# Softmax attention of two images in two blocks instead of six looped heads, and a selective scan with its side work at other steps

**Profiler page.** How to read it: one execution, slowest core, us unless ns; L and a number is a source line. 1 busy time by engine, 2 the same in 40 slices (tenths; PEclk the granted TensorE clock), 3 DMA queues, 4 the chain that set the end, 5 groups by cost and what they waited for, 6 DMA issues and landing times. The chain is left out here.

```text
span 5905.1 us, 54130 instructions
## 1 busy us (share of the span) xinstructions
PE 4882.1 (83%) x15186; PEld 2726.7 (46%) x15187; DVE 3428.7 (58%) x4954; ACT 2082.3 (35%) x3362; POOL 2321.0 (39%) x2102
## 2 busy tenths in 40 slices
PE   5877888987778886998997876473999899997797
PEld 3333333433333332554555554452555555555575
DVE  2999999999999997693862323574222200002113
ACT  2655666656666563322321111000222212212123
POOL 3888888888888885011120000182000000002102
PEclk7999999999999999999998888586999999995899
DMA  2444344334443342001000001100001000001233
GB/s 97 134 117 149 126 125 129 117 120 135 126 132 123 120 135 83 29 0 52 28 14 16 5 16 42 26 5 7 23 16 44 19 0 2 0 0 41 72 95 75
DMA packets 221102, 383.47 MB, mean 65 GB/s; under 512 B 35036, under 2 KB 208269, under 8 KB 216037
## 3 DMA queue, kind: packets, MB, share of 16 engines
q1 hardware_dynamic: 206868, 367.49, 19.6%
q0 software_dynamic: 7552, 7.81, 0.8%
q10 hardware_dynamic: 6480, 5.90, 0.4%
HBM read 334.99 MB, written 48.71 MB: 65 GB/s over the span
## 5 line engine op out<-in xcount | busy, mean ns | idle before, releaser
L917 POOL TENSOR_TENSOR DBU<-DU,BB 128x461 f32<-128x461 f32 (+1 forms) x1280 | 1371.4, 1085 | 330.6 <-DVE PS L961 320.1
L592 PE MATMUL PS<-G,ident 128*128 128x461 f32 (+1 forms) x2560 | 1158.3, 580 | 390.0 <-DVE G L972 388.0
L961 DVE TENSOR_TENSOR_SCAN PS<-PS,HC,DBU 128x461 f32<-128x461 f32 (+1 forms) x1024 | 1147.9, 1165 | 5.0 <-ACT PS L768 5.0
L768 ACT ACTIVATE PS<-DT,alog 128x461 f32<-128x461 f32 (+1 forms) x1280 | 825.8, 645 | 817.0 <-DVE PS L961 814.7
L592 PEld LDWEIGHTS PS<-G,ident 128*128 128x128 f32 x2560 | 462.1, 194 | 1051.5 <-DVE G L972 801.8
L972 DVE TENSOR_TENSOR G<-PS,CB 128x461 f32<-128x461 f32 (+1 forms) x1280 | 785.8, 623 | 38.7 <-PE PS L592 38.6
L2717 POOL TENSOR_TENSOR xs<-X 128x384 f32 x12 | 11.7, 991 | 829.7 <-issue 527.9
L2686 DVE TENSOR_TENSOR X<-X,PS 128x768 f32 x12 | 11.4, 954 | 553.5 <-PE PS L2653 553.5
L2581 DVE TENSOR_TENSOR Hg<-Hg,GB 128x384 f32<-128x384 f32 x192 | 106.7, 558 | 372.8 <-ACT Hg L2568 372.8
L2642 PE MATMUL PS<-QT,N 128*128 x864 | 310.3, 486 | 4.9 <-ACTq L2659 4.9
L2653 PE MATMUL PS<-AT,XT 128*128 128x384 f32 x864 | 310.5, 487 | 0.0
(11 more groups left out here) (423 smaller groups left out, 7515.8 us busy)
## 6 DMA issues: line engine op xcount, KB each, us to landing
BB<-proj_dram SPq DMA_DIRECT2D x256, 461.0 KB, 3.9
CB<-proj_dram SPq DMA_DIRECT2D x64, 922.0 KB, 6.1
BB<-proj_dram SPq DMA_DIRECT2D x64, 460.0 KB, 4.6
ew<-in_l_w SPq DMA_DIRECT2D x16, 1024.0 KB, 6.8
CB<-proj_dram SPq DMA_DIRECT2D x16, 920.0 KB, 5.9
GB<-gate_dram SPq DMA_DIRECT2D x12, 768.0 KB, 4.1
w_fc<-in_l_w_fc SPq DMA_DIRECT2D x4, 2048.0 KB, 11.8
XI<-xi_dram SPq DMA_DIRECT2D x8, 928.0 KB
```

Source lines behind the costliest of these rows:

```text
L592: pe.matmul(PS[:, j, :wide(g)], k.ident[:], G[:, S % 4, :wide(g)], start=False, stop=(n == DS - 1))\
L768: act.activation(DA(S), DT[:, j, :wide(g)], ACT.Exp, scale=w.alog[:, chunk(g)[1], j, n:n + 1]).then_inc(da_done, 1)
L917: pool.tensor_tensor(DBU[:, S % 4, :wide(g)], DU[:, j, :wide(g)], BB[:, 2 * u + n % 2, :wide(g)], ALU.mult).then_inc(dbu_done, 1)
L961: dve.tensor_tensor_scan(flow(HS(S), g), flow(DA(S), g), flow(DBU[:, S % 4, :wide(g)], g), start, ALU.mult, ALU.add).then_inc(h_done, 1)
```

**Old kernel.**

| | us |
| --- | --- |
| median of 3 runs (5889.35 to 5890.49) | 5890.46 |
| the profiled execution | 5906.89 |
| its span, first to last instruction | 5905.1 |
| of it the scan, 151 to 2320 | 2169 |
| of it the softmax attention, 3094.1 to 3652.5 | 558.4 |
| busy in the whole span: TensorE | 4882.1 |
| VectorE | 3428.7 |
| ScalarE | 2082.3 |
| GpSimd | 2321.0 |

**Reference program.**

```
h = layernorm(seq) * g + b + pos * pos_scale
xi, z = split(h @ in_proj_w.T)                 # 512 channels each
xs = silu(depthwise_conv4(xi) + conv_b)
dt, Bm, Cm = parts of xs @ xproj_w.T;  dt = softplus(dt @ dtproj_w.T + dtproj_b)
state = exp(dt * A) * state + (dt * xs) * Bm   # per token, channel and 16 states
y = sum over states (state * Cm) + xs * D;   y = y * silu(z)
out = seq + (y_forward + y_backward) @ out_proj_w.T
```

```
e = x @ W_embed[h].T + b_embed[h]     # 768 embedded channels
q, k, v = thirds of e along the tokens: 768 queries, 768 keys, 768 values
attn = softmax(q @ k.T * 256 ** -0.5);  outs[h] = attn @ v
out = concat(outs, tokens) @ W_out.T + b_out + x
```

**Change tried.**

**Attention.** One call handles both images, without hardware loops. `softmax_input` is one block: the normalisation of both images, 12 tiles of 384 tokens, with the weights of the three heads, 15 pieces, between the tiles' steps, and the transposes of the last third of each image's tokens; the second image gets an N of its own. All weights are loaded at the block's start. `softmax_heads` is one block with the six units: queries R twice, values in their own buffer AV, banks 6 and 7 used in turn by projections (r), values (v) and outputs (o) in a written order. The last row's turn-back goes between the two halves of the values, and the next unit's projections between the two halves of the outputs. In the diff the loop over `PIECES + 1` is TensorE's, the lines from `dve.wait_ge` on are VectorE's, both in `softmax_input`; the loop over units is TensorE's in `softmax_heads`.

```diff
-def softmax_attention(nc, k, A, b):
-    norm_image(nc, k, b, k.eps5)
+def softmax_attention(nc, k, A):
+        softmax_input(nc, k, A, w)
+        softmax_heads(nc, k, w)
...
+                for s in range(PIECES + 1):
+                    if s < NV:
+                        pe.wait_ge(x_summed, s + 1)
...
+                    if s >= 1:
+                        weights(s - 1)
+                    if 1 <= s <= NV:
+                        v = s - 1
+                        pe.wait_ge(sq_summed, v + 1)
...
+                    if 2 <= s <= NV + 1:
+                        v = s - 2
+                        pe.wait_ge(inverted, v + 1)
...
+                    if 2 <= s <= NV + 1:
+                        v = s - 2
+                        dve.wait_ge(spread, v + 1)
+                        root = k.PS[:, 2 + v % 2, P:P + T].rearrange("p (o t) -> p o t", o=1).broadcast_to([P, KC, T])
+                        dve.tensor_tensor(tile(v), tile(v), root, ALU.mult).then_inc(normalized, 1)
+                    if s >= 2:
+                        take_weights(s - 2)
+                    if s in (0, 4, 8):
+                        place(s // 4)
...
+                project(0)
+                for u in range(NU_):
+                    for t in range(ST):
+                        scores(u, t)
                         if t >= 1:
+                            turn_back(u, t - 1)
+                    values(u, 0)
+                    turn_back(u, ST - 1)
+                    values(u, 1)
+                    outputs(u, 0)
+                    if u + 1 < NU_:
+                        project(u + 1)
+                    outputs(u, 1)
...
-            with nc.Fori(0, NB) as b:
-                softmax_attention(nc, k, A, b)
+            softmax_attention(nc, k, A)
```

```diff
-                    if s == 10:
+                    if s == 11:
                         conv(h, 0)
-                    elif s == 12:
+                    elif s == 13:
                         conv(h, 1)
-                    elif s == 15:
+                    elif s == 16:
                         conv(h, 2)
-                    elif s == 18:
+                    elif s == 19:
                         conv(h, 3)
...
-                    if s == 22:
+                    if s == 48:
                         out(g - 1, 0, 0)
...
-                    if s == 47:
+                    if s == 55:
                         z(h, 0)
...
-                if s == 33 and is_rev(g - 1):
+                if s == 55 and is_rev(g - 1):
                     take_out(g - 1)
...
-                    if s == 52:
+                    if s == 58:
                         take_z(h, 0)
...
+                if is_rev(g):
+                    if s == 0:
+                        log_z(g, 0)
...
-                if is_rev(g) and s in (1, 3, 6, 9):
-                    gate_z(g, (1, 3, 6, 9).index(s))
+                if is_rev(g) and s in (5, 7, 9, 11):
+                    gate_z(g, (5, 7, 9, 11).index(s))
```

More of the change, by code:

```diff
@@ L560, in first @@
                     pe.wait_ge(dt_base, 2 * g + 1)
+                    if g and rev_before(g - 1):
+                        pe.wait_ge(o_added, rev_before(g - 1))
                     if rev:
@@ new lines, in _ @@
+            @block.gpsimd
+            def _(pool):
+                for s in range(NV + 2):
+                    if s < NV:
+                        if s >= DEEP:
+                            pool.wait_ge(mean_ready, s - DEEP + 1)
+                        pool.tensor_tensor(xs[:, s % DEEP, :], k.X[:, 0, s * T:(s + 1) * T], k.X[:, 1, s * T:(s + 1) * T],
+                                           ALU.add).then_inc(x_summed, 1)
+                    if s >= 2:
+                        v = s - 2
+                        pool.wait_ge(squared, v + 1)
+                        pool.tensor_tensor(sq[:, v % DEEP, 0, :], sq[:, v % DEEP, 0, :], sq[:, v % DEEP, 1, :], ALU.add)\
+                            .then_inc(sq_summed, 1)
@@ new lines, in _ @@
+                for s in range(PIECES + 1):
+                    if s < NV:
+                        pe.wait_ge(x_summed, s + 1)
+                        if s >= 2:
+                            pe.wait_ge(centered, s - 1)
+                        pe.matmul(k.PS[:, s % 2, :T], k.mean_w[:], xs[:, s % DEEP, :], start=True, stop=True)\
+                          .then_inc(mean_ready, 1)
+                    if s >= 1:
[3 more added lines that the diff above has]
+                        pe.wait_ge(sq_summed, v + 1)
+                        if v >= 2:
+                            pe.wait_ge(normalized, v - 1)
+                        for t in range(TT):
+                            mm = pe.matmul(k.PS[:, 2 + v % 2, t:t + 1], sq[:, v % DEEP, 0, t * P:(t + 1) * P],
+                                           k.mean_w[:, 0:1], start=True, stop=True)
+                        mm.then_inc(var_ready, 1)
+                    if 3 <= s <= NV + 2 and (s - 3) % NT >= FIRST_V:
+                        v = s - 3
+                        pe.wait_ge(normalized, v + 1)
+                        for t in range(TT):
+                            n = turned(v) + t
+                            if n >= 2:
+                                pe.wait_ge(t_done, n - 1)
+                            for i in range(KC):
+                                mm = pe.transpose(k.PS[:, 4 + n % 2, i * P:(i + 1) * P], tile(v)[:, i, t * P:(t + 1) * P],
+                                                  k.ident[:])
+                            mm.then_inc(t_ready, 1)
+                    if 2 <= s <= NV + 1:
+                        v = s - 2
+                        pe.wait_ge(inverted, v + 1)
+                        for t in range(TT):
+                            mm = pe.matmul(k.PS[:, 2 + v % 2, P + t * P:2 * P + t * P],
+                                           rstd[:, v % DEEP, t:t + 1].broadcast_to([P, P]), k.ident[:],
+                                           start=True, stop=True)
+                        mm.then_inc(spread, 1)
@@ new lines, in _ @@
+            @block.scalar
+            def _(act):
+                for s in range(NV + 3):
+                    if s < NV:
+                        act.wait_ge(centered, s + 1)
+                        if s >= DEEP:
+                            act.wait_ge(var_ready, s - DEEP + 1)
+                        act.activation(sq[:, s % DEEP, :, :], tile(s), ACT.Square).then_inc(squared, 1)
+                    if 1 <= s <= NV:
+                        v = s - 1
+                        act.wait_ge(var_ready, v + 1)
+                        if v >= DEEP:
+                            act.wait_ge(spread, v - DEEP + 1)
+                        act.activation(rstd[:, v % DEEP, :], k.PS[:, 2 + v % 2, 0:TT], ACT.Sqrt, bias=k.eps5[:])\
+                           .then_inc(rooted, 1)
+                    if s >= 3 and (s - 3) % NT >= FIRST_V:
+                        for t in range(TT):
+                            n = turned(s - 3) + t
+                            act.wait_ge(t_ready, n + 1)
+                            act.activation(w.XV[:, n // ST, n % ST, :], k.PS[:, 4 + n % 2, 0:C], ACT.Copy).then_inc(t_done, 1)
```

465 lines of the change are left out of this document (278 added, 187 removed).

**Estimate beforehand.** VectorE was taken to pace the scan, and TensorE to be the engine to shorten in the attention. Summed from the median: 5890.5 - 176 (attention) + 11 (scan) = 5725.5, forecast 5725 us; range 5668 to 5780.

**Effect.** Change in run time: -2.6%.

| | before | after |
| --- | --- | --- |
| median of 4 runs, us | 5889.91 | 5742.25 |
| lowest and highest | 5887.70, 5890.49 | 5738.24, 5744.21 |
| the profiled execution's span | 5905.1 | 5742.4 |
| scan, first scan to last product (the 2169 above ran on to 2320, 4 us past it) | 2164.8 | 2190.9 |
| softmax attention with its borders | 558.4 | 386.1 |

The ratio of the two is 0.9744, 95% interval 0.973 to 0.9758; by the medians alone it is 0.9749, 147.7 us less. The forecast was 5725.

What follows compares the result with a forecast made beforehand.

Steps and rivals of the forecast that it cites:

- the second rival: Attention units: the clock falls at the values as before, 15 us more, 5740; chance 0.15.
- The ring's step: First attention stage: weight piece, variance, spread, normalise, copy and signal wait on each other in turn, 5.6 us a step.
- The first rival: First attention stage: half clock all through, 47 us more, 5772; chance 0.12.
- The 3 us that the sum held ready: First attention stage: allowance within its 92 us in case full clock comes a piece later.
- step 40 (half clock): Scan: six waits behind TensorE's half clock after idling; half of them credited as gone, 3 us gained.
- steps 56, 57 (copy): Scan: the output copy, moved to step 55, makes VectorE stand 3.0 us in each of 9 chunks, 27 us lost.
- steps 62, 63 and next steps 0, 1 (gate): Scan: gate work moved late makes VectorE wait, 17 us in ten chunks, 3 more before chunk 9.
- The stall before scan 56: Scan: VectorE waits 3.0 us in 9 chunks for an exponential queued behind the output copy, 27 us.
- (2): Scan: output products moved from steps 22 to 26 to 48 to 52; gains 5 us at step 30, 3 at step 40.
- (1): Scan: four convolutions one step later, accumulations 0.15 to 2 us early; 26 us gained, ScalarE costing up to 0.1 a chunk.
- The base: Whole kernel: differences taken from the median, 5890.46 us, though worked out on the profiled execution, 5906.89, 16.4 above it.

Runs made afterwards that it cites:

- e8: The changed kernel with the last turn-back of each attention unit ahead of both halves of the values again; 5760.55 us, ratio 0.9782.
- e6: The changed kernel with each bias piece's 24 one-column matmuls widened to 256 columns, of which one is used; 5737.27 us, ratio 0.9738.
- e2: The kernel before with the changed kernel's rearranged scan, its attention left as it was; 5915.35 us, ratio 1.0043.
- e3: The changed kernel's attention; of the scan's edits only the convolutions one step later, the rest as in the kernel before; 5712.36 us, ratio 0.9699.
- e9: e3 with the output product's four parts at steps 23, 25, 27, 29 instead of 22, 23, 25, 26; 5689.30 us, ratio 0.9664.
- e5: The changed kernel with ScalarE's copy of the output product at step 57 instead of 55; 5730.02 us, ratio 0.9731.
- e7: The changed kernel; in the first attention stage VectorE copies a weight piece before it normalises a tile; 5724.47 us, ratio 0.9719.
- e10: The scan of e9 with the first attention stage of e7; 5672.25 us, ratio to the kernel before 0.9627.

**Why the prediction was right, and where it was not.**

The time, 5742, lies in the range and 17 above the forecast. Two terms make the difference, and they lie in different stages. The number alone lies nearer to the second rival, 5740, half clock at the values of each unit; the trace rules that out, as the unit shown above ran at 1.00.

**Attention: right, 4 us off.** 176 less was predicted, 172.3 came. First stage, first instruction to last addition: 92 predicted, 93.6 measured (3120.90 to 3214.45). Barrier: 1.3, 1.6. Second stage: 286, 288.5; a unit's period 47.0, 47.34 (scores at 3223.74, 3271.18, 3318.52 and so on), and 1.7 of the rest are the first projections, 6.95 at half clock for 5.2. The ring's step, 5.6, took 5.6 (pieces at 3138.02 and 3143.62), though no row showed the 0.2 and 0.1 in it for latency and signal: start to start the trace has 2.72 for the piece, 0.58, 0.96 and 0.87 for variance, spread and normalisation, and 0.47 for the copy. The remaining waits are where they were put, though not in the size: TensorE waits 3.7 us in six units for the first turn-back's softmax and 3.8 us in six for ScalarE's copies ahead of the second half of the values.

```profile
3251.57 0.82 PE L1652 MATMUL PS<-ident,PR 128*128 128x128 f32 x6
...
3253.02 8.01 PE L1662 MATMUL PS<-PT,XV 128*128 128x384 f32 x24 [0.63 <-ACT PT L1701]
```

This is what answers to the earlier trace rows: the last turn-back, 2.41 us of waiting before, stands here without a wait, and the values behind it run at full clock. e8 showed that it is the move that took the wait away, and with it the fall of the clock in five units of six.

**The clock of the first stage: right in the outcome, wrong in the reason.** I had taken full clock because dense weight pieces would hold it up, with the transposes as the danger. The first rival (half clock throughout, 47 us) did not come, but four half-clock spells did: 3150.9 to 3157.8, 3185.1 to 3188.5, 3205.5 to 3209.0, and 3212.4 to 3219.2, into the first projections. e6 showed the pieces with one column a matmul to be the cause of three; that of the third spell stays open. Up to the stage's end they cost some 5.5 us (an estimate: 2.3 and 0.8 above steps of 5.6 us, 1.7 and 0.7 in the last two pieces). The 3 us that the sum held ready for a clock that comes up one piece late were not needed, as the second piece ran at full level (2.75 us). So that the stage came within 2 us is in part luck. "TensorE: Matmul & The Clock Gate" of the Trainium skill, Part 4: PE-mode transpose, says that transposes do not count as busy as matmuls do. In this mix, e6's trace shows no price for it: with every transpose in its place the clock stays at full level from the second piece to the stage's end, the stretch with most of the transposes included:

```profile
3131.00:3217.40 86.40, 73.39 (x393) 60.15 (x391) 26.82 (x51) 15.77 (x34) 16.61 (x17) 1.00 0.01 4
3165.00:3175.00 10.00, 8.75 (x54) 6.69 (x52) 3.11 (x6) 3.46 (x9) 3.06 (x4) 1.00 0.00 0
```

**Scan: the direction right, the size 15 us short.** +11 was predicted, +26 measured (e2: +26.3). By VectorE's waits, step by step of a chunk, added up over the 20 chunks of either trace:

| where VectorE waits | before | after | difference | predicted |
| --- | --- | --- | --- | --- |
| steps 16 and 22 (convolutions) | 26.6 | 0 | -26.6 | -26 |
| step 30 (output product) | 5.5 | 0 | -5.5 | -5 |
| step 40 (half clock) | 6.5 | 8.9 | +2.4 | -3 |
| steps 56, 57 (copy) | 0 | 29.1 | +29.1 | +27 |
| steps 62, 63 and next steps 0, 1 (gate) | 3.4 | 22.5 | +19.1 | +20 |
| step 20 (accumulations), 25 (exponentials) | 0 | 4.8 | +4.8 | 0 |
| steps 10, 11 | 1.9 | 0.3 | -1.6 | -2 |

Of the five large terms four stand within about 2 us; the fifth, step 40, came out the other way. The stall before scan 56, predicted at 3.0 in nine chunks, is this in chunk 6:

```profile
867.87 2.25 DVE L963 TENSOR_TENSOR_SCAN PS<-PS,HC,DBU 128x461 f32<-128x461 f32 x2
...
880.86 1.71 PE L566 MATMUL PS<-Z,w_out 128*128 128x460 f32 x4
...
882.60 0.94 ACT L754 ACTIVATE X<-PS 128x920 f32<-128x920 f32 x1 [5.20 <-PE PS L566]
...
883.43 0.64 ACT L778 ACTIVATE PS<-DT,alog 128x461 f32<-128x461 f32 x1
...
884.11 1.18 DVE L963 TENSOR_TENSOR_SCAN PS<-PS,HC,DBU 128x461 f32<-128x461 f32 x1 [2.96 <-ACT PS L778]
```

Read upwards: the scan waits 2.96 for the exponential at 883.43, that one stands behind the copy at 882.60, and the copy has waited 5.20 for the last output matmuls (880.86). Scan 48 began at 867.87: the last output is ready 14.7 us later (14.5 predicted), the exponential at 16.2 (16.2), and scan 56 was due at 13.3 (13.2).

What fell short: step 40 (5.4 us: I had credited half of those waits), the small waits at steps 20 and 25 (4.8), and some 4.3 that no wait accounts for: 3.3 of it is VectorE's busy time, 2124.1 for 2120.8, instructions of the same kind and number that took slightly longer; the cause is open. The failed step is thus (2)'s "I give the six of that kind half", where they grew from 6.5 to 8.9; (1)'s "costs up to 0.1 a chunk" for ScalarE's convolutions, where twelve waits of step 25 took 2.5; and (1)'s "I find the accumulations 0.15 to 2 us early", where four products of step 20, in chunks 0, 5, 10 and 15, waited 0.55 each for theirs.

**The base: right.** Working from the median and not from before's profiled execution was right: its extra 16 us lay in the last layer.

**What the prediction did not see** is that (1) pays in full only together with (2). In its sum they are separate gains. e3 shows that, with the output product left in its place, 20 of the 26 us come back: 8.5 at step 30, 5.8 at step 20, the rest in smaller waits. Moving it to steps 48 to 52 frees the place and costs 29 us at the new one; e9 frees it with a move of one to three steps, and the price there is eight waits of 0.3 (0.8 in chunk 10) at step 34.

**What to carry to other kernels.**

When an engine paces a loop of pairs, look for the gaps of its partner (here behind every odd step) and put side work there before moving it far away; a gap that is used up by one edit is missing to the next, so sum the edits of one place together. A copy that an in-order engine makes on behalf of another holds up everything behind it: put it behind the arrival of what it copies, not at a free step, and see that what follows on its list has arrived too (e5: half the stall moved to the next copy). Where an in-order engine has two things to fetch, fetch the one that has long been ready first, so that its bank comes free; the ring then opens (e7).

**What was not expected of the hardware.**

One-column matmuls cost more than their time: 24 of them, 2.7 us at full clock, brought the 1.2 GHz level, during them or up to 2.4 us behind, and it lasted into the next wide work: in all three places of after, in the first and the last in e7 and e10 (there too the projections behind the last took 7.1 us), and in none when they were 256 columns wide. In e7 and e10 the second such piece had no fall behind it, so they do not always bring one.

The step-40 waits are not a property of the scan's code alone. With the scan's instructions the same, word for word, they came to 8.9 us in seven chunks (after, e2), 6.4 in five (e6) and 3.6 in four (e7, e8). Each follows a stretch in which TensorE idles for the gate and then runs its projections at half clock. Where the clock falls in the chunk decides it. In all seven places of after it falls at step 37 or 38; in its chunks 7 and 8 the same fall comes at step 45, and VectorE waits for nothing. Columns as in the earlier trace rows, chunk 6 with the wait, chunk 7 without:

```profile
850.40:853.70 3.30, 3.30 (x6) 0.84 (x5) 3.30 (x6) 1.30 (x2) 2.12 (x2) 0.50 0.00 0
976.70:980.00 3.30, 3.30 (x5) 1.36 (x5) 3.30 (x6) 2.58 (x4) 2.07 (x3) 0.50 1.03 253
```

In e9 there was no such wait and in e10 one (1.2 us); whether the new place of the output product helps there or two executions were lucky is open, and it was not tried further.
